# Clearing a scatter buffer in 24 large transfers, scattering one batch step earlier, and moving two shared units to the closing stage

### What is the reference?

```python
x = x + layernorm(mamba(layernorm(x)))            # 16 batches
h = layernorm(x).reshape(-1, 256)                 # 4096 tokens
scores = softmax(h @ gate_w.T); w, idx = top_k(scores, 6)
buf = zeros((64, 768, 256)).at[expert, position].add(h[token])   # sorted by expert
eo = (silu(buf @ w_gate) * (buf @ w_up)) @ w_down                # each expert
y = zeros_like(h).at[token].add(eo[expert, position] * w)
y = y + (silu(h @ sh_gate.T) * (h @ sh_up.T)) @ sh_down.T        # shared
x = x + layernorm(y)
```

### Which lines change?

The first 512 rows of 4 experts are cleared by one transfer (16 in all), the last 256 rows of 8 experts by one (8 in all). In the latter, 64 partitions write 4 rows each where 128 wrote 2 each, taking the lower and the upper 64 partitions in turn. `LATE` goes from 6 to 5: batch b is scattered in step b + 6. `EARLY` goes from 10 to 8: units 8 and 9 go to the closing stage, and the places of the units among the combines are spread anew.

```diff
-LATE = 6
+NEAR = 4
+FAR = 8
+LATE = 5
-EARLY = 10
+EARLY = 8
...
-            return [u for u in range(EARLY, NB + 1) if max(0, 3 * (u - EARLY) - 5) == i]
+            return [u for u in range(EARLY, NB + 1) if max(0, 5 * (u - EARLY) // 2 - 4) == i]
...
-            for at, j0, j1, done in ((0, 0, WIDE, st_x), (WR, WIDE, CAPT, st_far)):
-                for e in range(NE):
-                    first = 1 + e * CAP + at
-                    sp.dma_start(x_rows[first:first + (j1 - j0) * P].rearrange("(p j) c -> p j c", p=P),
-                                 blank[:, j0:j1]).then_inc(done, 16)
+            slots = x_rows[1:1 + NSLOT].rearrange("(e r) c -> e r c", r=CAP)
+            for e in range(0, NE, NEAR):
+                sp.dma_start(slots[e:e + NEAR, 0:WR].rearrange("e (p j) c -> p e j c", p=P),
+                             blank[:, None, 0:WIDE, :].to_broadcast([P, NEAR, WIDE, ROW])).then_inc(st_x, 16)
+            for i, e in enumerate(range(0, NE, FAR)):
+                low = i % 2 * (P // 2)
+                sp.dma_start(slots[e:e + FAR, WR:CAP].rearrange("e (p j) c -> p e j c", p=P // 2),
+                             blank[low:low + P // 2, None, 0:WIDE, :].to_broadcast([P // 2, FAR, WIDE, ROW])).then_inc(st_far, 16)
...
-            sp.wait_ge(st_x, NE * 16)
-            sp.wait_ge(st_far, NE * 16)
+            sp.wait_ge(st_x, NE // NEAR * 16)
+            sp.wait_ge(st_far, NE // FAR * 16)
...
                 if q == 0:
-                    pool.wait_ge(st_x, NE * 16)
+                    pool.wait_ge(st_x, NE // NEAR * 16)
                 if q == WR // SEQ * 12:
-                    pool.wait_ge(st_far, NE * 16)
+                    pool.wait_ge(st_far, NE // FAR * 16)
```

### What does the profiler show before the change?

The page is one execution under the profiler, slowest core; times in us unless marked ns, Lnnn a source line. Parts: engine busy times, 40 slices in busy tenths (PEclk is TensorE's granted clock), DMA queues, the critical chain, the costliest instruction groups (busy, mean ns, idle before and its releaser), DMA issues.

```text
span 1148.9 us, 22794 instructions
## 1 busy us (share of the span) xinstructions
PE 1067.2 (93%) x5889; PEld 818.9 (71%) x5890; DVE 633.5 (55%) x1846; ACT 566.5 (49%) x1263; POOL 712.7 (62%) x634
## 2 busy tenths in 40 slices
PE   6999999499999999898999999999999999999981
PEld 5788888388888877785666666666666667666761
DVE  4788999499999973313333443332333343433297
ACT  5987888288888855322323333332332233332143
POOL 3223268278888787770736876764583875765586
PEclk9999999799999998998999999999999999999895
DMA  9999999993222223334969998996897998997655
GB/s 328 396 383 385 355 303 297 303 305 117 87 76 84 79 87 119 129 127 133 216 132 196 221 217 205 209 229 134 190 178 178 202 235 187 204 219 119 129 170 178
DMA packets 145765, 230.90 MB, mean 201 GB/s; under 512 B 16032, under 2 KB 114464, under 8 KB 145568
## 3 DMA queue, kind: packets, MB, share of 16 engines
q1 hardware_dynamic: 103872, 168.88, 46.3%
q0 software_dynamic: 41824, 61.21, 27.5%
HBM read 91.58 MB, written 138.44 MB: 200 GB/s over the span
## 4 chain that ended last, share of the span: by engine, by line
PE 68%; SPq 16%; DVE 4%; issue 4%; POOL 3%; DMA 2%; ACT 2%; DVEq 0%; POOLq 0%; ACTq 0%
PE bank L681 47%; SPq L382 16%; PE bank L977 8%; PE bank L684 6%; PE bank L982 6%; DMA x_rows<-we_all 1%; POOL x_rows L553 1%; PE bank L698 1%; DVE c_st L1328 1%; POOL c_rs L667 0%; PE bank L703 0%; DVE cacc L1625 0%; DVE fin L1634 0%; DVE acc L1352 0%; DMA yb<-y_rows 0%
## 5 line engine op out<-in xcount | busy, mean ns | idle before, releaser
L624 POOL DMA_INDIRECT y_rows<-eo,rowid x220 | 341.0, 1550 | 207.2 <-issue 94.8
L681 PE MATMUL bank<-xgT,we_all 128*128 128x384 f32 (+1 forms) x1104 | 299.5, 426 | 4.0 <-DVE xgT L1567 3.1
L553 POOL DMA_INDIRECT x_rows<-hx,slot_i x192 | 199.9, 1041 | 74.7 <-issue 53.9
L681 PEld LDWEIGHTS bank<-xgT,we_all 128*128 128x128 f32 x1104 | 176.6, 188 | 94.4 <-issue 8.4
L681 PE MATMUL bank<-xT,win 128*128 128x256 f32 x640 | 152.9, 387 | 0.1
L1576 DVE TENSOR_TENSOR hid<-sg,bank 128x512 f32<-128x512 f32 x64 | 44.0, 688 | 176.7 <-PE bank L681 176.7
L681 PEld LDWEIGHTS bank<-xT,win 128*128 128x128 f32 x640 | 119.0, 194 | 15.4 <-issue 0.8
L1279 ACT ACTIVATE eo<-bank,wrow 128x256 f32<-128x256 f32 x128 | 53.8, 471 | 135.6 <-PE bank L982 114.3
L1352 DVE SCALAR_TENSOR_TENSOR acc<-bank,convp,acc 128x253 f32<-128x253 f32 (+2 forms) x288 | 116.1, 471 | 3.8 <-ACT acc L1111 3.8
L977 PE MATMUL bank<-we_all,hid 128*128 128x256 f32 x440 | 106.3, 381 | 2.0 <-DVE eo L1597 2.0
L977 PEld LDWEIGHTS bank<-we_all,hid 128*128 128x128 f32 x440 | 83.9, 191 | 28.1 <-issue 2.4
(11 more groups left out here) (203 smaller groups left out, 1770.5 us busy)
## 6 DMA issues: line engine op xcount, KB each, us to landing
x_rows<-we_all SPq DMA_DIRECT2D x64, 642.0 KB, 19.3
xg<-x_rows SPq DMA_DIRECT2D x64, 481.5 KB
we_all<-in_we SPq DMA_DIRECT2D x64, 368.0 KB
x_rows<-we_all SPq DMA_DIRECT2D x64, 321.0 KB
y_rows<-we_all SPq DMA_DIRECT2D x2, 4864.0 KB, 36.4
we_all<-in_we SPq DMA_DIRECT2D x64, 128.0 KB
yb<-y_rows SPq DMA_DIRECT2D x32, 256.0 KB, 3.3
we<-in_we SPq DMA_DIRECT2D x128, 48.0 KB
```

What stands on the lines that cost most here:

```text
L553: pool.indirect_dma_start(x_rows, bass.IndirectOffsetOnAxis(ap=slot_i[f % HRING][:, k:k + 1], axis=0), hx[f % HRING][:, k // TOPK, :], Non ...
L624: pool.indirect_dma_start(y_rows[par], bass.IndirectOffsetOnAxis(ap=idx[:, j:j + 1], axis=0), src[:, j, :], None, bounds_check=YROWS - 1, ...
L681: return nc.tensor.matmul(out, lhsT, rhs, start=first, stop=last)
```

### How long did it take before?

| what | value |
|---|---|
| time, median of 3 | 1147.33 us |
| the profiled execution's time; its span | 1150.65 us; 1148.9 us |
| TensorE busy (share of the span) | 1067.2 us (93%) |
| VectorE, ScalarE, GpSimd busy | 633.5, 566.5, 712.7 us |
| chain of waits: PE; SyncE's queue at L382 | 68%; 16% |
| GpSimd idle before a scatter, for the clearing DMA | 20.3 us, once |
| clearing transfers, issued from and to | 6.2 to 207.1 us |
| combine of two batches in the closing stage, starts (VectorE L1625) | 1105.13, 1108.14 us |

### What was predicted before the run?

It took the clearing, the end of the scatters and the closing stage's chain of combines to bound the time where the change acts: -2 - 12 + 3 = -11 us, giving 1136 us, range 1126 to 1152.

### What happened to the run time?

The kernel now needs 3.4% more time.

The changed kernel takes 1186.82 us (median of 4 runs, 1177.8 to 1193.36) against 1147.21 us for the kernel before (4 runs, 1145.23 to 1150.87): a ratio of 1.0335, 95% interval 1.0273 to 1.0397. It is 3.4% slower. The profiled execution took 1177.8 us with a span of 1176.0 us, 27.1 us over the span before; it is the shortest of the four, so the profile accounts for 27.1 of the 39.6 us by which the medians differ.

A forecast was written before the change was run, and what follows sets the result against it.

The forecast's parts named there:

- 4-row pieces move at 389 GB/s, so the last part saves about 16 us and lands near 196 us.: Last-256-row clears, 21 MB: 389 instead of 298 GB/s saves about 16 us; landing near 196 us, not 221.6.
- If reading 64 partitions halves the rate, the clears land 50 us later, the stall is 60 us and the kernel ends near 1170 us.: Last-part clears, strongest way to the other side: about 195 GB/s, stall about 60 us, 1170 us; slower by over 0.5%: 0.18.
- Scattering one step earlier leaves a stall of about 19 us.: GpSimd before batch 2's scatter, now due at 177.06 us: a stall near 19 us stays.
- 12 us gained at the end of the scatters.: After batch 15's slots: 12 scatters instead of 24, experts' first loads near 505 us instead of 516.94, 12 us gained.
- 2 to 3 us lost in the closing stage.: Chain of combines: two more units among them, 4.13 us apart with a unit between against 3.0; 2 to 3 us lost.
- the sum of -11 us: Whole kernel: -2 for the clearing, -12 for the end of scatters, +3 for the closing; 1136 us.
- 2 us ahead: Mamba pipeline, at the step after batch 2's stall: only about 2 us ahead of before.

### Why was the prediction wrong?

The main cause: the clears of each expert's last 256 rows read the lower or the upper 64 SBUF partitions, and such a read is slow. With the scatters of two batches beside them the DMAs moved 277 to 290 GB/s at a full DMA share. With the scatters put back a step, the same clears moved 259 GB/s before any scatter was issued. While all 128 partitions were read it was 407. The last clear landed at about 233 us, and GpSimd, and the Mamba pipeline with it, stood 54.5 us where it had stood 20.3. With only the choice of partitions altered, every second one instead of 64 adjacent ones, the DMAs moved 391 GB/s where the change moved 277, the wait fell to 19.7 us, and the kernel took 1143.3 us instead of 1186.8.

The Trainium skill, page "SBUF — State Buffer", section "Door 1: The DMA port swizzle (why `[64,N]` ≈ `[32,N]`)", gives a reason: it says that DMA bandwidth depends on how many of 16 SBUF ports the partitions reach, that partitions 0 to 63 reach eight of them, and that all 128 reach 16. The traces agree: with the lower half alone 204 GB/s, with all partitions 407. By that page's port table every second partition reaches all 16, and 64 such partitions ran at 391 GB/s. What a trace shows of this is the rates, not the ports.

Point by point:

- "4-row pieces move at 389 GB/s, so the last part saves about 16 us and lands near 196 us." This is the step that failed. The prediction took the rate from transfers that read all 128 partitions and charged the length of the piece alone. Read from adjacent halves, the clears let batch 2's scatter go only at 233.85 us. For 4-row pieces read from every second partition the rate was right (210 ns for a piece of 5136 bytes, where those at 389 GB/s took 213), and the scatter went at 196.5 us. That this meets the 196 is in part luck: 16 us from 221.6 give about 206, and the prediction has no working for the other 10 us. The clears took 70.8 us there from the first piece to the last, against 93.4 in the kernel before, so 22.6 us less and not 16.
- "If reading 64 partitions halves the rate, the clears land 50 us later, the stall is 60 us and the kernel ends near 1170 us." The danger was seen, and this is the side on which it ended, but with too small a chance (0.18 for slower). Its size was near: a stall of 54.5 us, and 1177.8 us for the profiled run; the median is 1186.8. But its own terms do not add up to what it wrote: 50 us on top of a stall of 19 are 69, and on top of 1136 us are 1186. The stall came nearer to what it wrote, the median to what its terms give. One half alone did halve the rate (204 GB/s); taking the halves in turn gave a part of it back (259).
- "Scattering one step earlier leaves a stall of about 19 us." Right when the clears land at 196 us (19.7 us of wait). But the earlier step adds its own price to a late landing: batch 2's scatter went 12.2 us later than before and, counted in pipeline steps, another step of 24.5 us behind. With the scatters put back a step and the slow clears kept, the kernel took 1176.4 us, 10.4 less by the medians; the profiled executions differ by 2.3 us only, because the clears landed 10 us later in that one. The price of the step is therefore worked out from the marks of the traces and not shown by that run's time.
- "12 us gained at the end of the scatters." Held: from batch 15's slots to the experts' first loads it was 28.4 us before and 16.7 after, 11.7 less. The count behind it was off: 21 scatters went out after that mark in the kernel before, not 24.
- "2 to 3 us lost in the closing stage." Mis-sized: it lost 5.0 us (79.7 to 84.6). Part of it lies at the end: the last shared unit's copy on ScalarE stands behind the normalization of batch 14 and starts at 1165.17 us, so the last combine starts at 1165.84, 6.1 us after the one before; in the kernel before this last gap was 3.8 us.

```profile
1134.96 0.68 DVE L1625 TENSOR_TENSOR cacc<-rest,hT_all 128x512 f32<-128x512 f32 x1
...
1138.72 0.69 DVE L1625 TENSOR_TENSOR cacc<-rest,hT_all 128x512 f32<-128x512 f32 x1 [1.15 <-POOL rest L660]
```

So even with the clears as fast as forecast the sum of -11 us was too good. The kernel with every second partition took 1143.3 us and not 1136, a gain of 0.55% (ratio 0.9945). Its profiled span is 6.8 us shorter than that of the kernel before. The pipeline was not 2 us ahead but 2.2 behind at batch 15's slots (490.78 against 488.56 us), the end of the scatters gained 11.7 us (loads at 507.5 us), the experts 2.5, and the closing stage lost 5.1 (84.8 us).

### What carries over to other kernels?

When a DMA is reshaped, look at which partitions it reads and not only at the bytes per piece: 64 partitions taken with a step of two moved 391 GB/s in a window where the lower and the upper 64 in turn moved 277. A full DMA share is no proof of full bandwidth; compare GB/s at the same share. And before a consumer is moved forward, see whether its producer lands in time: in a pipeline a wait for the same landing that falls a step earlier is a step longer.

### What did the runs show of the hardware that was not expected?

Transfers from one half of the partitions keep all 16 DMA engines marked busy (share 0.97 at 204 GB/s) instead of leaving half of them free. Grouping alone made pieces of the same length faster: while 4-row pieces were written from all partitions, the DMAs moved 407 GB/s with 16 transfers against 389 with 64. With 2-row pieces 8 transfers took 118 ns per piece against 138 with 64, there with the scatters a step earlier as well. The reason was not looked for.
